# Scores in 32x64 tiles beside the value products, and a maximum straight from PSUM

## The edit

Scores use 32x64 tiles as the value products do: the 64 dimensions of a head are split in two halves, accumulated one after the other, and the 128 queries in two halves side by side, so one step's scores occupy four of the eight tiles. The value products of a step occupy the other four, 128 columns each instead of 256, and are issued between the two halves of the scores. q and k are placed for that layout by 8 DMAs a head each instead of 2. For query tiles 0 to 5 VectorE computes only the negated maximum from PSUM, without the bias, and ScalarE reads the scores from PSUM; tiles 6 and 7 stay as they were. The y pieces cover a head each on 64x128 tiles, and pieces take whole PSUM banks. The order of pieces, the waits, and the rings (2 score tiles in SBUF instead of 4) follow. In the diff "..." also stands for removed lines that the kernel above shows.

```diff
@@ -45,35 +45,38 @@
 LN_EPS = 1e-5
 BIG = 3.0e38
 
-SCORE_RING = 4
-EXP_LAG = 1
-T_LAG = 2
+SCORE_RING = 2
+SLOTS = 2
+T_LAG = 1
 QUAD = 32
 QUADS = P // QUAD
 KEY_BLOCKS = T // QUAD
...
+SIDE = QT // 2
+RUN_COLS = SIDE * QUAD
+PHASE = QT // 2
+
+PLAIN = QT - CORNER // P
+PHASE_BLOCKS = KEY_BLOCKS // PHASE
+
+PV_FIRST = 2
+FIRST_QUADS, LAST_QUADS = 0, 1
+
+
+PIECES = ((0, "v", 1, 1, 0), (2, "y", 0, 2, -1), (4, "q", 0, 2, 1), (6, "q", 1, 0, 1), (8, "k", 0, 1, 1),
+          (10, "y", 1, 2, -1), (12, "k", 1, 2, 1), (14, "v", 0, 0, 1))
+FIRST_PIECES = (("q", 0, 2), ("q", 1, 0), ("k", 0, 1), ("k", 1, 3), ("v", 0, 2))
+
+LAST_Y = {STEPS + PV_FIRST: 0, STEPS + PV_FIRST + PHASE + 1: 1}
 INVERT_STEP = {2: 1, 10: 0}
-DRAIN = 12
-Y_BUFFERS = 2
+DRAIN = 13
...
+def multiplied_at(u, s):
+
+    if s >= STEPS + PV_FIRST:
+        part = s - STEPS - PV_FIRST - 1
+        return [(pair, part, 2 * u + 1) for pair in range(2)] if 0 <= part < PHASE else []
+    a, t = s // QT, (s - PV_FIRST) % QT
+    run = 2 * u + a - (1 if s % QT >= PV_FIRST else 2)
+    if isinstance(run, int) and run < 0:
+        return []
+    return [(t // PHASE, t % PHASE, run)]
...
-        q_set = [sbuf(f"q_set{a}", [P, T]) for a in range(2)]
-        k_set = [sbuf(f"k_set{a}", [P, HALF]) for a in range(2)]
+
+        q_set = [sbuf(f"q_set{a}", [P, 2, HALF]) for a in range(2)]
+        k_set = [sbuf(f"k_set{a}", [P, 2, HALF]) for a in range(2)]
         v_set = [sbuf(f"v_set{a}", [P, QUADS, QT, DH]) for a in range(2)]
 
-        s_ps = ctx.enter_context(nc.psum_tensor("s_ps", [P, 2, T], F32))
+        s_ps = ctx.enter_context(nc.psum_tensor("s_ps", [P, SLOTS, T], F32))
         o_ps = ctx.enter_context(nc.psum_tensor("o_ps", [P, QUADS, 512], F32))
...
-                def place_qk(n, a):
-                    rows = slice(DH * a, DH * a + DH)
+                def place_q(n, a):
+                    sync.wait_ge(qk_staged, 4 * n + 2)
+                    sync.sem_inc(sync_passed, 1)
+                    if not (isinstance(n, int) and n == 0):
+                        sync.wait_ge(scored, 4 * (STEPS * n - (QT if a == 0 else 0)))
+                    for quad in range(QUADS):
+                        for dims in range(2):
+                            src = stage[DH * a + QUAD * dims:DH * a + QUAD * dims + QUAD, 0, :]
+                            dst = q_set[a][QUAD * quad:QUAD * quad + QUAD, dims, :]
+                            if quad < 2:
+                                src = src.rearrange("p (c k) -> p c k", c=4)[:, 0:4:3, :]
+                                dst = dst.rearrange("p (c k) -> p c k", c=2)
+                            else:
+                                src = src[:, HALF // 2:HALF // 2 + HALF]
+                            sync.dma_start(dst, src).then_inc(q_placed[a], 16)
+
+                def place_k(n, a):
                     sync.wait_ge(qk_staged, 4 * n + 4)
                     sync.sem_inc(sync_passed, 1)
+                    for quad in range(QUADS):
+                        half = quad % 2
+                        for dims in range(2):
+                            sync.dma_start(k_set[a][QUAD * quad:QUAD * quad + QUAD, dims, :],
+                                           stage[DH * a + QUAD * dims:DH * a + QUAD * dims + QUAD, 1,
+                                                 half * HALF:(half + 1) * HALF]).then_inc(k_placed[a], 16)
+
+                def place_v(n, a):
+                    sync.wait_ge(v_staged, 2 * n + 2)
+                    sync.sem_inc(sync_passed, 1)
                     if not (isinstance(n, int) and n == 0):
...
+                        for pair in range(2):
+                            sync.wait_ge(pv_done[pair], 4 * (2 * n - 1 + a))
                     for quad in range(QUADS):
                         for block_of_tile in range(QUADS):
                             sync.dma_start(v_set[a][QUAD * quad:QUAD * quad + QUAD, block_of_tile, :, :],
@@ -558,14 +564,19 @@
                     if not (isinstance(n, int) and n == 0):
                         sync.wait_ge(v_staged, 2 * n)
                     sync.dma_start(h_unit[:, :], hT[:, bass.ds((n % B) * T, T)]).then_inc(h_copied, 16)
-                    place_qk(n, 0)
-                    place_qk(n, 1)
+                    place_q(n, 0)
+                    if not (isinstance(n, int) and n == 0):
+                        place_v(n - 1, 1)
+                    place_k(n, 0)
+                    place_q(n, 1)
+                    place_k(n, 1)
                     place_v(n, 0)
-                    place_v(n, 1)
 
                 place(0)
-                with sync.Fori(1, UNITS) as n:
+                place(1)
+                with sync.Fori(2, UNITS) as n:
                     place(n)
+                place_v(UNITS - 1, 1)
...
@@ -686,31 +693,32 @@
                     b = ln2_batch(u, s, LN2_ROOT)
                     if b is not None:
                         ln2.root(act, b)
...
+                    if s < STEPS:
+                        act.wait_ge(biased, g + 1)
+                        r = s % SCORE_RING
+                        if s % QT == 0 and live(u, s - STEPS):
+                            act.wait_ge(inverted, 2 * (u - 1) + s // QT + 1)
+                        plain = s % QT < PLAIN
+                        nc.scalar.activation(scores[:, r, :], s_ps[:, s % SLOTS, :] if plain else scores[:, r, :],
+                                             ACT.Exp, scale=1.0 if plain else -1.0, bias=low[:, r:r + 1],
+                                             accum_out=row_sum[:, s:s + 1]).then_inc(exped, 1)
+                    for pair, part, run in multiplied_at(u, s):
+                        if part == PHASE - 1:
+                            act.wait_ge(pv_done[pair], 4 * run + 4)
+                            nc.scalar.activation(
+                                o_t[:, :, 2 * QUAD * pair:2 * QUAD * (pair + 1)].rearrange("p t (q c) -> p q t c", q=2),
+                                o_ps[:, 2 * pair:2 * pair + 2, 0:RUN_COLS].rearrange("p q (t c) -> p q t c", c=QUAD),
+                                ACT.Copy).then_inc(o_t_done[pair], 1)
+                    piece = piece_at(u, s)
+                    if piece:
+                        evict(*piece, pieces_until(u, s))
...
@@ -723,19 +731,25 @@
                             dve.wait_ge(strip_ready[a], u // B + 1)
                         if live(u, s - SCORE_RING):
                             dve.wait_ge(turned, g - SCORE_RING + 1)
-                        dve.wait_ge(scored, g + 1)
+                        dve.wait_ge(scored, 4 * g + 4)
                         dve.sem_inc(dve_passed, 1)
-                        first = min((QT - 1 - qt) * P, CORNER)
-                        nc.vector.tensor_tensor_reduce(
-                            out=scores[:, r, :], in0=s_ps[:, s % 2, :], in1=strip[a][:, first:first + T],
-                            scale=-1.0, scalar=BIG, op0=ALU.add, op1=ALU.min,
-                            accum_out=low[:, r:r + 1]).then_inc(biased, 1)
+                        if qt < PLAIN:
+
+                            nc.vector.tensor_reduce(low[:, r:r + 1], s_ps[:, s % SLOTS, :], axis=AX.X, op=ALU.max,
+                                                    negate=True).then_inc(biased, 1)
+                        else:
+                            first = min((QT - 1 - qt) * P, CORNER)
+                            nc.vector.tensor_tensor_reduce(
+                                out=scores[:, r, :], in0=s_ps[:, s % SLOTS, :], in1=strip[a][:, first:first + T],
+                                scale=-1.0, scalar=BIG, op0=ALU.add, op1=ALU.min,
+                                accum_out=low[:, r:r + 1]).then_inc(biased, 1)
                     i = s - T_LAG
                     if live(u, i) and i < STEPS:
                         dve.wait_ge(exped, g - T_LAG + 1)
                         run = (i % STEPS) // QT
                         if i % QT == 0 and live(u, i - STEPS):
-                            dve.wait_ge(pv_done, 2 * (u - 1) + run + 1)
+                            for pair in range(2):
+                                dve.wait_ge(pv_done[pair], 4 * (2 * (u - 1) + run + 1))
                         nc.vector.transpose(p_turned[:, run, i % QT, :],
...
                     elif what == "y":
-                        a = i // 2
-                        pe.wait_ge(o_t_done, 2 * n + a + 1)
+                        for pair in range(2):
+                            pe.wait_ge(o_t_done[pair], 2 * n + i + 1)
                         pe.wait_ge(wout_ready, n + 1)
...
+                        for t in range(SIDE):
+                            for side in range(2):
+                                rows = slice(DH * side, DH * side + DH)
+                                last = nc.tensor.matmul(o_ps[:, bank + side, t * D:(t + 1) * D], o_t[rows, t, :],
+                                                        wout_gated[rows, i * D:(i + 1) * D],
```

(124 more changed lines are left out.)

227 lines of the change are left out of this document (78 added, 149 removed).

## The computation

```python
# x [4, 1024, 128]; h = layernorm(x) * (1 + ca) + sa
q, k, v = heads(h @ w_qkv.T)                      # 16 heads of 64
scores = einsum('bhid,bhjd->bhij', q, k) * 64 ** -0.5
rel = arange(t)[None, :] - arange(t)[:, None] + (t - 1)
scores = scores + rel_bias[rel].transpose(2, 0, 1)[None]   # rel_bias has 255 rows, the index is clamped
out = einsum('bhij,bhjd->bhid', softmax(scores), v)
x = x + ga * (out @ w_out.T)
```

## Baseline

| | before |
|---|---|
| time, median of 3 (lowest to highest) | 1562.65 us (1561.59 to 1562.67) |
| the profiled execution: its own time | 1561.68 us |
| its span | 1559.9 us |
| TensorE matmuls busy | 1455.5 us (93%) |
| TensorE weight loads busy | 897.5 us (58%) |
| VectorE busy | 1392.4 us (89%) |
| ScalarE busy | 933.4 us (60%) |
| GpSimd busy | 516.7 us (33%) |
| mean granted clock of TensorE | 0.969 |

### One profiled run, no edit

One profiled execution on the slowest core, in us unless ns is written; L12 is line 12 of the kernel. 1 busy time (PEld: TensorE's weight loads), 2 busy tenths in 40 slices (PEclk: granted clock), 3 DMA queues, 4 the chain that ended last, 5 costly groups with the idle time before them and its releaser, 6 DMA issues. The chain is left out here.

```text
span 1559.9 us, 52409 instructions
## 1 busy us (share of the span) xinstructions
PE 1455.5 (93%) x20997; PEld 897.5 (58%) x20997; DVE 1392.4 (89%) x1971; ACT 933.4 (60%) x1555; POOL 516.7 (33%) x490
## 2 busy tenths in 40 slices
PE   6799999999999999999999999999999999874677
PEld 3356656566666565665665656666656565552565
DVE  7599999999999999999999999999999999997996
ACT  4466666666666666666666666666666666652342
POOL 4312232223222322123222322232223322456865
PEclk8799999999999999999999999999999999997897
DMA  6444444444444443444444444444444444410000
GB/s 191 110 102 102 109 118 105 100 106 111 104 108 103 104 104 92 94 109 107 101 104 113 116 101 100 106 114 108 100 98 106 100 96 93 99 29 1 7 20 28
DMA packets 90237, 148.95 MB, mean 95 GB/s; under 512 B 22208, under 2 KB 35712, under 8 KB 90192
## 3 DMA queue, kind: packets, MB, share of 16 engines
q1 hardware_dynamic: 88208, 143.43, 39.0%
q0 software_dynamic: 1840, 4.52, 0.9%
q10 hardware_dynamic: 144, 0.39, 0.1%
HBM read 9.85 MB, written 4.19 MB: 9 GB/s over the span
## 5 line engine op out<-in xcount | busy, mean ns | idle before, releaser
L696 ACT ACTIVATE scores<-scores,low 128x1024 f32<-128x1024 f32 x512 | 587.5, 1148 | 301.0 <-DVE low L729 301.0
L729 DVE CUSTOM_DVE_ANT_0 scores<-s_ps,strip 128x1024 f32<-128x1024 f32 x512 | 619.1, 1209 | 131.3 <-PE s_ps L841 118.0
L739 DVE STREAM_TRANSPOSE p_turned<-scores 128x1024 f32<-128x1024 f32 x512 | 634.9, 1240 | 0.0
L841 PE MATMUL s_ps<-k_set,q_set 64*128 64x512 f32 x2048 | 534.3, 629 | 14.2 <-DVE low L729 7.4
L859 PE MATMUL o_ps<-p_turned,v_set 32*64 32x256 f32 x16384 | 517.6, 380 | 11.5 <-ACT y_out L681 11.5
L859 PEld LDWEIGHTS o_ps<-p_turned,v_set 32*64 32x64 f32 x16384 | 372.0, 132 | 214.1 <-issue 110.8
L604 POOL TENSOR_TENSOR y_out<-y_out,row_inv 128x512 f32<-128x512 f32 x128 | 133.1, 1040 | 725.9 <-ACT y_out L681 725.9
L841 PEld LDWEIGHTS s_ps<-k_set,q_set 64*128 64x128 f32 x2048 | 172.6, 188 | 216.2 <-issue 130.9
L607 POOL TENSOR_TENSOR x_sb<-x_sb,y_out 128x512 f32<-128x512 f32 x128 | 164.5, 1285 | 10.1
L819 PEld LDWEIGHTS o_ps<-wout_gated,o_t 128*128 128x128 f32 x1024 | 119.1, 191 | 50.2 <-issue 47.2
L826 PE MATMUL o_ps<-hT,w_pair 128*128 (+1 forms) x512 | 130.0, 397 | 7.6 <-issue 6.0
(11 more groups left out here) (115 smaller groups left out, 715.5 us busy)
## 6 DMA issues: line engine op xcount, KB each, us to landing
v_set<-v_stage SPq DMA_DIRECT2D x1024, 64.0 KB, 2.0
q_set<-stage SPq DMA_DIRECT2D x128, 256.0 KB, 3.7
h_unit<-hT SPq DMA_DIRECT2D x32, 512.0 KB, 3.3
k_set<-stage SPq DMA_DIRECT2D x128, 128.0 KB, 3.7
x_sb<-x_in SPq DMA_DIRECT2D x4, 512.0 KB, 6.9
corner_up<-bias_t SPq DMA_DIRECT2D x1, 2048.0 KB, 10.1
corners<-corner SPq DMA_DIRECT2D x1, 2048.0 KB, 7.5
strip<-corners POOLq DMA_DIRECT2D x16, 128.0 KB, 2.9
```

The costliest lines, as they stand in the source:

```text
L696: nc.scalar.activation(scores[:, r, :], scores[:, r, :], ACT.Exp, scale=-1.0, bias=low[:, r:r + 1], accum_out=row_sum[:, i:i + 1]).then_in ...
L729: nc.vector.tensor_tensor_reduce(out=scores[:, r, :], in0=s_ps[:, s % 2, :], in1=strip[a][:, first:first + T], scale=-1.0, scalar=BIG, op0 ...
L739: nc.vector.transpose(p_turned[:, run, i % QT, :], scores[:, i % SCORE_RING, :]).then_inc(turned, 1)
L841: last = nc.tensor.matmul(s_ps[:, t % 2, h * HALF:(h + 1) * HALF], q_set[a][rows, qt * P:(qt + 1) * P], k_set[a][rows, :], start=True, sto ...
```

## On the chip

The changed kernel takes 2062.66 us (median of 4 runs, 2061.42 to 2064.01) against 1562.12 us: 1.32 times as long, 95% interval 1.3182 to 1.3227. That is 500 us, 15.6 us for each of the 32 units.

What follows compares the result with a forecast made beforehand. SyncE's chain of copies was to bound the kernel: 25 + 15 + 2.5 = 42.5 us a unit, above TensorE's 40; 32 units at +0.2 us, with a longer start and drain, gave 1572 us, range 1495 to 1680.

Steps and rivals of the forecast that it cites:

- TensorE's unit at 40 us: TensorE per unit: steps 27.7 us, projections and y about 9 us, changes of shape some 3 us, together 40 us.
- SyncE's chain of copies at 42.5: Before the next unit's first score: 25 us, 24 value copies (15 us) and landing (2.5 us), 42.5 us a unit.
- the columns' time: TensorE's step, scores and value products side by side on array halves: 64 value products of 128 columns take 1.73 us.
- 27 ns a pass: Value products: 27 ns each for 256 columns on eight tiles today, the same for 128 columns on four tiles.
- The term of 1.73 us a step, 27.7 us a unit: TensorE's steps: 64 value products at 27 ns, with scores beside them, make 1.73 us a step, 27.7 us a unit.
- The forecast's slow branch: TensorE's step: 80 matrix instructions at 27 ns, 2.16 us, 7 us more a unit, about 1700 us; no own chance given.
- where the forecast had 25: SyncE's value copies: free to start at the tenth step, counted as 25 us of the 42.5 us chain.
- not 17.5: End of SyncE's chain: 24 value copies, 15 us, and their landing, 2.5 us, before the next unit's first score.
- half a unit of 21.01 us twice: TensorE's old loop: groups of y pieces follow one another 21.01 us apart, so a unit takes 42.0 us.
- VectorE's part: VectorE: 40.5 us a unit before; twelve of sixteen steps get shorter, giving 39 us, below TensorE and the copies.
- where I had 133: VectorE's plain maximum, twelve of sixteen steps: each loses the 83 ns and perhaps 50 ns more.

## Afterwards

### Why the prediction was wrong

The kernel runs 32 units of 16 steps, with pieces (the projections of q, k and v, and y) between the steps. The forecast had TensorE's unit at 40 us and SyncE's chain of copies at 42.5, and so a program of about the old time (1572 us, 1495 to 1680). In the timelines, averaged over 17 to 23 whole units, the unit went from 41.7 to 58.0 us: the stretches of scores and value products from 31.5 to 44.7 us, the pieces from 9.9 to 9.1, idle time of TensorE (gaps over 0.15 us) from 0.3 to 4.2. With nothing changed but TensorE's loop written out the unit is 52.6 us: 42.5, 8.6 and 1.5.

- **The main cause is TensorE's step (the scores of one query tile and their share of value products).** Before, scores and value products took turns; from the starts in the timeline, all of them in half a unit come to 15.7 us, 1.96 us a step. I forecast that on halves of the array side by side they would take 1.73 us, the columns' time. A step without a piece takes 2.45 us. With the loop written out, so that its jumps play no part, the steps still cost 11.0 of the 16.3 us that a unit has grown. A step runs in two halves, each with four score matmuls of 512 columns and sixteen value products of 128, every one in two passes. In each half the weight loads and value products stop 0.23 us until the scores' second passes have ended, and the next scores come late. Two kernels show that the columns do not make the 2.45 us: with value products of twice the columns and half the number, on the same tiles, the step takes 1.77 us; with scores of half the columns, 96 passes instead of 80, about 1.8 us. The second one also shows that a price per instruction does not. What both have less of is short matmuls queued behind a long one. The Trainium skill, "TensorE: Matmul & The Clock Gate", section "Architectural detail: the array is 16× 32×32, not 1× 128×128", gives TensorE a queue of 64 with a partial window for reordering. The trace agrees with that as far as it goes: a half step is 40 passes with 40 loads, 80 instructions, and has the pause; with 48 between one group of scores and the next, in both of the other forms, there is none. How deep the queue is was not measured, and that the queue is the reason is not shown.
- **The step that failed was to take 27 ns a pass from 256-column products on eight tiles and assume that long and short passes mixed on four tiles each would also follow at the columns' pace.** The term of 1.73 us a step, 27.7 us a unit, measured 2.45 us and, with the steps beside pieces, 42.5 us. The forecast's slow branch, 80 passes at 27 ns, 2.16 us and 1700 us in all, had the right place and too small a size. It would have hit by luck: over the half unit the old value products took 7.84 / 256 = 30.6 ns each, and 80 of those make 2.45 us, but 96 passes in about 1.8 us show that passes have no such price.
- **Taking the pause out of the step won far less than it cost, 109 us.** The kernel with the wide value products takes 1953.21 us; without the loop they win 68 us (1900.21 to 1832.47). There the steps cost 7.8 us a unit less, but the y pieces, which that form makes of 128-row products again, make the pieces 1.7 us longer, and TensorE idles 3.5 us more. So the size of the first cause is read from TensorE's starts, and no run gives it back whole.
- **A second cause was not thought of: the jump back of TensorE's loop.** The program's matmul records went from 20997 to 43269, and the instruction packets loaded from 28 to 379. At each of the 27 jumps TensorE stood idle 3.4 to 4.1 us and then ran in part at the lower clock (granted 0.55 to 0.79 on average in the 10 us after five of these pauses). With its loop written out and nothing else changed the kernel takes 1900.21 us: 162 us, a third of the loss.
- **The chain of small copies, on which the forecast of 42.5 us a unit was built, does not set the changed kernel, but it stands right behind.** Copies did get slower, 12.64 / 16 = 0.79 us each instead of 0.62. With 30 of a unit's 65 copies left out the time fell by only 5 us: at the jump TensorE mostly starts 2.5 to 4.2 us after the last copy of k has landed (25 of 27 units). A wait that stands where a chain would end is no proof of that chain. With the loop written out the same chain binds: there the first score of all 31 units starts 0.09 us after the last copy of k has landed, at a cost of about 1 us of idle time a unit. Its form was as forecast, its size was not. In the unit that starts at 998 us the value copies began 32.5 us after the first score, where the forecast had 25, and the steps are longer by then; from there to the landing it took 19.9 us and not 17.5: 52.4 us instead of 42.5. The forecast also took half a unit of 21.01 us twice; the other half is 20.58, so that the old unit was about 41.6 us and not 42.0.
- **VectorE's part was sized about right and decides nothing in the changed kernel.** The plain maximum takes 1225 ns against 1209 + 83: 67 ns saved, where I had 133. In the changed kernel, undoing it moves the time by 6 us (0.3%), which is no difference; put alone into the kernel before it costs 35 us. TensorE, which bounds that kernel, must then wait for exponentials to free the buffers: the weight loads for scores stand idle 127 us in all until an exponential is done, where before they stood 71 us until a maximum was.
- **The causes are not all of it.** With wide value products and no loop the kernel takes 1832.47 us, 271 us more than before. Freeing the buffers early did not shorten that (1846.59 us). Its trace names waits of TensorE that the kernel before has next to nothing of: 94 us before pieces for ScalarE's copies of the value products' sums, 37 us for exponentials that free a score buffer, and about 1.2 us at each unit's start for the last copy of k. No run took one of these away, so what each is worth stays open.

### What to carry to other kernels

An idle stretch marked "issue" names nobody: take the suspected cause away before believing it, and look when the copies that the engine waits for have landed, 2.5 to 4.2 us earlier in the kernel with the loop and 0.09 us earlier in the one without. And when a repair takes 0.68 us out of each of 512 steps and wins 109 us, ask what else the repair changed and what waits next.
